# Layer normalisation of the hashed attention stage: rows normalised on ScalarE instead of VectorE

### Which function is being tuned?

```python
def _layernorm(x, axis=-1, eps=1e-05):
    m = jnp.mean(x, axis=axis, keepdims=True)
    v = jnp.var(x, axis=axis, keepdims=True)
    return (x - m) / jnp.sqrt(v + eps)
...
        Q, K, V = (heads(Wq), heads(Wk), heads(Wv))
        scale = jnp.clip(jnp.exp(logit_temp), 0.01, 20.0)
        projK = jnp.einsum('bhtd,dp->bhtp', K, planes_T).reshape(Bx, H, Tx, l_tables, k_bits)
        logitsK = jnp.einsum('bhtlk,kr->bhtlr', jnp.tanh(projK) / scale, protos_T)
        probsK = jax.nn.softmax(logitsK, axis=-1).reshape(Bx, H, Tx, s)
        bucket_K = jnp.einsum('bhts,bhtd->bhsd', probsK, K)
        bucket_V = jnp.einsum('bhts,bhtd->bhsd', probsK, V)
        scores = jnp.einsum('bhtd,bhsd->bhts', Q, bucket_K) / jnp.sqrt(jnp.float32(dim))
        attn = jax.nn.softmax(scores, axis=-1)
        out = jnp.einsum('bhts,bhsd->bhtd', attn, bucket_V)
        out = out.transpose(0, 2, 1, 3).reshape(Bx, Tx, D)
        return out @ Wo.T + bo
...
    x = _layernorm(x + _L3_attn_ref(x, L3_attn_Wq, L3_attn_Wk, L3_attn_Wv, L3_attn_Wo, L3_attn_bo, L3_attn_planes_T, L3_attn_protos_T, L3_attn_logit_temp), axis=-1)
```

### Which lines change?

VectorE computed `(acc - mean) * rstd` for each of the four tiles of a group. Now ScalarE computes `rstd * acc + offset` with an Identity activation for each tile, at the end of its own step 2, behind the two tanh activations. GpSimd makes `-mean`, and after the root `offset = -mean * rstd`, with one more semaphore between root and offset.

```diff
@@ -1208,6 +1208,9 @@
         y_done, summed, biased = sem("y_done"), sem("summed"), sem("biased")
         dve_step, pre, pre_pe, pre_mask, pre_act = sem("dve_step"), sem("pre"), sem("pre_pe"), sem("pre_mask"), sem("pre_act")
 
+        norm_root_made = sem("norm_root_made")
+        minus_mean = sb("minus_mean", [P, TILES])
+        offset = sb("offset", [P, TILES])
         wqs = sb("wqs", [P, P])
         wkp = sb("wkp", [P, 4 * P])
         ob = sb("ob", [P, P])
@@ -1277,9 +1280,12 @@
                     pool.wait_ge(norm_stats, g + 1)
                     if g:
                         pool.wait_ge(norm_done, g)
-                    pool.tensor_tensor(core.var_eps[:], core.meanvar[:, :, 1], core.eps[:], ALU.add).then_inc(norm_eps, 1)
+                    pool.tensor_tensor(core.var_eps[:], core.meanvar[:, :, 1], core.eps[:], ALU.add)
+                    pool.tensor_scalar(minus_mean[:], core.meanvar[:, :, 0], -1.0, None, ALU.mult).then_inc(norm_eps, 1)
                     pool.wait_ge(norm_eps, g + 1)
-                    pool.tensor_tensor(core.rstd[:], core.var_eps[:], core.minus_half[:], ALU.pow).then_inc(norm_rstd, 1)
+                    pool.tensor_tensor(core.rstd[:], core.var_eps[:], core.minus_half[:], ALU.pow).then_inc(norm_root_made, 1)
+                    pool.wait_ge(norm_root_made, g + 1)
+                    pool.tensor_tensor(offset[:], minus_mean[:], core.rstd[:], ALU.mult).then_inc(norm_rstd, 1)
 
                 for n, step in sections:
                     if unit_last(n, step) is not None:
@@ -1559,6 +1565,14 @@
                     act.wait_ge(projected, g + 1)
                     act.copy(feat(g), bank[:, 0, :]).then_inc(turned_out, 1)
 
+                def norm(g):
+                    act.wait_ge(norm_stats, g + 1)
+                    act.wait_ge(norm_rstd, g + 1)
+                    for t in range(TILES):
+                        last = act.activation(core.x_tok[:, g * TILES + t, :], core.acc[:, t, :], ACT.Identity,
+                                              bias=offset[:, t:t + 1], scale=core.rstd[:, t:t + 1])
+                    last.then_inc(norm_done, 1)
+
                 def keys_copy(n):
                     act.wait_ge(keys_turned, n + 1)
                     if n:
@@ -1616,6 +1630,8 @@
                         query_out(project_at(n, step))
                     if hash_at(n, step) is not None:
                         hash_tanh(hash_at(n, step))
+                    if (n, step - 1) in output_at:
+                        norm(output_at[n, step - 1])
                     if (n, step) in turn_at:
                         store(turn_at[n, step])
 
@@ -1715,14 +1731,6 @@
                         last = dve.bn_aggr(core.meanvar[:, t, :], core.stats[:, t, :])
                     last.then_inc(norm_stats, 1)
 
-                def norm(g):
-                    dve.wait_ge(norm_stats, g + 1)
-                    dve.wait_ge(norm_rstd, g + 1)
-                    for t in range(TILES):
-                        last = dve.tensor_scalar(core.x_tok[:, g * TILES + t, :], core.acc[:, t, :], core.meanvar[:, t, 0:1],
-                                                 core.rstd[:, t:t + 1], ALU.subtract, ALU.mult)
-                    last.then_inc(norm_done, 1)
-
                 for n, step in sections:
                     if unit_at(n, step) is not None:
                         corner_max(unit_at(n, step))
@@ -1741,8 +1749,6 @@
                         values_copy(kv_at(n, step))
                     if (n, step) in output_at:
                         residual(output_at[n, step])
-                    if (n, step - 1) in output_at:
-                        norm(output_at[n, step - 1])
 def ternary_ffn(core, name, w, out):
```

### What does the profiler show before the change?

One profiled execution on the slowest core, in us unless ns is written; L12 is line 12 of the kernel. 1 busy time (PEld: TensorE's weight loads), 2 busy tenths in 40 slices (PEclk: granted clock), 3 DMA queues, 4 the chain that ended last, 5 costly groups with the idle time before them and its releaser, 6 DMA issues. The chain is left out here.

```text
span 2373.6 us, 50075 instructions
## 1 busy us (share of the span) xinstructions
PE 2061.2 (87%) x20550; PEld 1642.7 (69%) x20550; DVE 1429.3 (60%) x3461; ACT 815.3 (34%) x1312; POOL 730.0 (31%) x939
## 2 busy tenths in 40 slices
PE   5888887899997999997999968887788887679998
PEld 3656665788885777776888866765566665448887
DVE  4556654555555445445777766736999999543443
ACT  1333333322221333333222212232344444355553
POOL 1444445101111222215655543322444444200000
PEclk7999989899998999997999988887799998879999
DMA  3000000000001000001011000000000000000000
GB/s 118 2 2 2 2 2 2 1 1 1 1 1 54 2 2 2 2 2 54 19 36 35 20 31 19 1 1 1 1 2 2 2 2 2 2 1 5 10 10 14
DMA packets 16994, 27.71 MB, mean 12 GB/s; under 512 B 3057, under 2 KB 12796, under 8 KB 15743
## 3 DMA queue, kind: packets, MB, share of 16 engines
q1 hardware_dynamic: 16766, 24.51, 3.2%
HBM read 22.41 MB, written 2.10 MB: 10 GB/s over the span
## 5 line engine op out<-in xcount | busy, mean ns | idle before, releaser
L1038 DVE TENSOR_REDUCE a_smax<-bank 128x2 f32<-128x320 f32 (+2 forms) x512 | 232.4, 517 | 188.8 <-PE bank L776 188.7
L427 DVE TENSOR_TENSOR m_hid<-m_silu,bank 128x512 f32<-128x512 f32 x256 | 175.7, 687 | 225.6 <-PE bank L256 167.0
L322 ACT ACTIVATE m_silu<-bank 128x512 f32<-128x512 f32 x256 | 153.1, 598 | 446.7 <-PE bank L256 446.7
L265 PEld LDWEIGHTS bank<-wide,m_hid 128*128 128x128 f32 x2048 | 268.0, 193 | 25.7 <-DVE m_hid L427 6.9
L265 PE MATMUL bank<-wide,m_hid 128*128 128x128 f32 x2048 | 273.5, 277 | 5.6 <-DVE m_hid L427 5.6
L935 ACT ACTIVATE a_prob<-bank 128x768 f32<-128x768 f32 (+1 forms) x256 | 179.8, 754 | 273.2 <-PE bank L811 273.1
L254 PE MATMUL bank<-m_x_hi,m_w_hi 128*128 128x512 f32 x512 | 225.9, 441 | 1.1 <-DVE m_w_lo L409 1.1
L256 PE MATMUL bank<-m_x_hi,m_w_lo 128*128 128x512 f32 x512 | 204.1, 399 | 0.0
L255 PE MATMUL bank<-m_x_lo,m_w_hi 128*128 128x512 f32 x512 | 202.6, 396 | 0.0
L1261 POOL TENSOR_TENSOR a_corner<-a_corner,a_csum 128x1024 f32<-128x1024 f32 x64 | 123.6, 1932 | 235.3 <-DVE a_csum L1670 235.3
L805 PE MATMUL bank<-a_qf,a_kz 32*128 32x160 f32 (+2 forms) x2048 | 130.7, 344 | 34.0 <-DVE a_smax L1038 28.6
(11 more groups left out here) (402 smaller groups left out, 4401.4 us busy)
## 6 DMA issues: line engine op xcount, KB each, us to landing
wide<-in_m_w SPq DMA_DIRECT2D x6, 1024.0 KB, 6.8
fold_wst<-in_f_up SPq DMA_DIRECT2D x9, 512.0 KB, 4.0
fold_wst<-in_f_down SPq DMA_DIRECT2D x9, 512.0 KB, 4.9
x_tok<-in_x SPq DMA_DIRECT2D x4, 512.0 KB, 6.1
wide<-in_f_h SPq DMA_DIRECT2D x2, 1024.0 KB, 7.5
out<-x_tok SPq DMA_DIRECT2D x8, 256.0 KB, 2.3
wide<-in_f_w SPq DMA_DIRECT2D x3, 256.0 KB, 2.9
w_l_wqkv<-in_l_wqkv SPq DMA_DIRECT2D x2, 192.0 KB
```

Of the source, the lines that this page charges most:

```text
L265: last = pe.matmul(bank[:, DOWN + nth % 2, t * P:(t + 1) * P], hid[:, k % 2, t * P:(t + 1) * P], w2[:, f, :], start=(f % FT == 0 and t == ...
L322: act.activation(silu[:, k % 2, :], bank[:, UP1 + k % 2, :], ACT.Silu).then_inc(silu_done, 1)
L427: dve.tensor_tensor(hid[:, k % 2, :], silu[:, k % 2, :], bank[:, UP3 + k % 2, :], ALU.mult).then_inc(hid_done, 1)
L1038: last = dve.tensor_reduce(smax[:, s, qt, h:h + 5:4], bank[:, b:b + 2, c:c + keys], AX_X, ALU.max)
```

### How fast was the old version?

| | before |
|---|---|
| median of 3 runs | 2375.91 us |
| the profiled execution | 2375.37 us |
| its span in the profile | 2373.6 us |
| busy: TensorE matmul / VectorE / ScalarE / GpSimd | 87% / 60% / 34% / 31% |
| normalisation at L1722, first and last start | 1808.4 us, 2106.7 us |
| its 32 instructions: shortest / median / longest | 249 / 335 / 2021 ns |

### What did the forecast say?

The prediction took VectorE to bound the hashed stage. Seven groups at 2.61 us save 18 us, TensorE takes back 2 us, leaving 16 us: 2360 us, between 2354 and 2369.

### Faster or slower?

Run time stayed within half a per cent, down by 0.47%.

The changed kernel takes 2368.1 us (median of 5 runs, 2364.16 to 2368.36); the kernel before, over its 5 runs, 2380.83 us (2372.58 to 2380.99). The ratio is 0.9953 with a 95% interval of [0.9934, 0.9971], so the change saves about 11 us, between 7 and 16. The profiled execution took 2365.79 us, with a span of 2364.1 us.

The account below looks back on a forecast made before the run.

Parts of the forecast that it names:

- VectorE bounds the stage: Hashed stage: VectorE, busy 38.39 of 40 us, is the limit; work taken from its in-order queue comes off the period.
- 2.61 us a group: VectorE's queue in an even section: removing one group's normalisation frees 2.61 us.
- Seven of the eight groups lie in the dense part: Hashed stage: seven of eight groups save 2.61 us each, 18 us together.
- The last group is in the drain, I count nothing: End of the stage: one group's work is a chain on either engine, so no gain or loss was counted.
- wait for nobody: GpSimd: two operations on 128x4 add 0.4 us, but the root begins six microseconds ahead of use, so nobody waits.
- Four activations in ScalarE's gap: ScalarE, ahead of its copy: four added activations take 1.5 us and fit into 1.96 us of idle time.
- at most 0.37: ScalarE: one tile's activation takes at most 0.37 us, the time of a copy of 128x256, twice as wide.
- TensorE takes 2 us back: TensorE, 83% busy, its pieces between waits closer together: takes back 0.3 us a group, 2 us in all.
- The feared slower case: ScalarE: activations of 1 us each or a function table change delay exponentials, adding 8 x 2 us, 2392 us; slower had chance 0.03.

Follow-up runs that it names:

- one tile on VectorE: Kernel before, with VectorE normalising only the first of each group's four tiles, the other three left unnormalised: 2364.29 us, ratio 0.9940.

### Why was the prediction right in its mechanism and wrong in its size?

**The main cause.** The change saves about 11 us because VectorE, the fullest engine of the hashed stage, lost 2.69 us of its in-order queue (1.58 of them a wait on GpSimd) in each of five groups of sequences, those that are normalised while VectorE still has corner work (the maxima, subtractions and sums of the softmax over the buckets). In that part, the dense part, its busy time went from 224.01 to 210.60 us, and that part's length from 252.26 to 238.10 us. With ScalarE normalising only those five groups the same part took 238.43 us; with ScalarE normalising only the other three it took 252.24 us, as before. The other three groups fall into the drain, the end of the pipeline, where VectorE is busy 19.40 of 56.09 us.

**VectorE bounds the stage: right, for the dense part.** The prediction read this from 38.39 busy us in 40, and the time followed its queue: 13.41 us less busy time, 14.16 us less length. It is not one for one in every group: the five gained between 1.79 and 3.71 us, and in the changed kernel two groups with equal VectorE time took 48.81 us at a TensorE clock of 0.97 and 50.15 at 0.93.

**2.61 us a group: right.** This is what one group's normalisation cost VectorE. It was read as the distance of two starts with the normalisation (3.08 us) less that without (0.47 us). After the change the distance is 0.47 us. What the prediction did not see is that most of the 2.61 us was no work. With the normalisation put ahead of the corner sums, still on VectorE, the four tiles took 1.11 us in place of 2.69, and the kernel 2370.75 us against 2378.07: 7 of the 11 us were to be had by moving four instructions, on the same engine, away from a GpSimd operation that one of them waited for.

**"Seven of the eight groups lie in the dense part": wrong, and this is the step that failed.** I multiplied one group's saving by seven; five groups lie there. In the kernel before, the corner work of VectorE starts for the last time at 2020.6 us, and the statistics of groups 5, 6 and 7 come at 2052.8, 2086.9 and 2103.2 us. The pipeline does a sequence's corners three sections ahead of its queries and normalises its group four sections behind them, so three of eight groups are normalised after the last corners. The number of groups was in the code, and in the starts of the line, whose spacing falls from 52 to 34 and 16 us. That is 2 x 2.61 = 5.2 us too much.

**"The last group is in the drain, I count nothing": mis-sized.** Three groups are, and the drain took 2.21 us longer: 0.67, 0.53 and 1.01 us from group 5 on. With only these three on ScalarE it took 57.09 us against 55.47, 1.62 us longer, and nothing of that came between groups 5 and 6 (34.08 us against 34.09). So the 0.67 us are not shown to come from the change: TensorE's clock was 0.50 there for 6 us in the changed kernel, 0.78 in the other two. For group 7, GpSimd's minus-mean and offset, which "wait for nobody" in the dense part, lie on the chain (0.49 us), and ScalarE's four tiles take 0.52 us longer to the store than VectorE's.

**Four activations in ScalarE's gap: right in the dense part, in part by luck.** They take 1.64 us, a little over the estimate of 1.5, and the idle time ahead of the next copy went from 1.96 to 0.43 us. A single one takes 0.481 us (median), not "at most 0.37", which I took from a copy twice as wide; that neighbours overlap made up for it. In group 6, in the drain, there was no such gap: ScalarE waited 4.38 us for GpSimd's offset, and the copy of the attention behind it came 4.81 us after the statistics where it had come 1.80 us after them. The Trainium skill, "ScalarE: Activation LUTs", section "What ACT_TABLE_LOAD costs", gives 186 ns plus 0.833 ns per element and about 93 ns for each of scale and bias when it is a pointer, so an estimate by it for 128 elements is 186 + 107 + 2 x 93 = 479 ns, and it says that neighbours overlap by about 93 ns. The trace agrees: 481 ns, and four in 1.64 us, where 4 x 481 - 3 x 93 is 1.65.

**"TensorE takes 2 us back": did not happen.** VectorE's idle time in the dense part went from 28.25 to 27.50 us. What the profile puts down to a wait there is all for TensorE, 24.6 us before and 23.7 us after. So TensorE does end last at times, but the change did not make that longer. When the same four instructions were only moved ahead on VectorE, it did take 1.9 us back (8.69 us less busy time, 6.77 us less length).

**The sum.** Forecast: -18.3 + 2 = -16.3 us. Measured in the two profiles, from the first statistics to the last store: -11.95 us. The 4.3 us between them are two groups too many (5.2) and the drain (2.2), less the 2.0 that TensorE did not take and 1.1 that the five groups gave beyond 5 x 2.61. With the two groups put right and all else left as it was, the forecast would have been -11.1 us, close to the measured one, but only because the drain and TensorE's share cancel: that would have been luck. The measured 2368.1 us still lie inside the stated 2354 to 2369, at their edge. The rest of the distance from 2360 us is not in the stage as the profiles show it: 2375.91 us, from which I subtracted, is the median of three runs that lie 8 us apart, and 15 later runs of the same kernel had 2378.07 us. In the two profiles the hashed stage starts at 1626.0 and 1628.7 us, after the same code.

**The feared slower case** (1 us for each activation, or a change of the function table, holding up ScalarE's exponentials)**: did not come about.** Neither 1 us for an activation nor a change of the function table is in the timeline; in the dense part the four start right behind the tanh and ScalarE is idle for 0.43 us after them, until its next copy.

### What carries over to other kernels?

Before multiplying a saving by a count, list the starts of the line and see in how many of them the engine is still the limit; in a software pipeline the late pieces of the last groups run in the drain, where a shift to a slower engine costs. Look at shortest, median and longest of one line on VectorE: where the longest of equal instructions is eight times the shortest, look at what GpSimd does in that time, and move the instruction before moving it to another engine. The best of what was measured splits by group: ScalarE where VectorE is full, VectorE in the drain: from the first statistics to the last store 293.88 us, against 295.78 with all groups on ScalarE and 307.73 with all on VectorE as before. The whole executions do not separate the first two (2367.07 and 2368.1 us), and some 0.7 of the 1.90 us between them lies between groups 5 and 6, where TensorE's clock differed.

### What did the runs show of the hardware?

- A tensor_scalar of 128x128 in single precision on VectorE, 0.25 to 0.35 us by itself, took 2.015 us when it started together with a GpSimd tensor_tensor on 128x1024 (1.93 us), and 1.21 us beside one on 128x512 (1.26 us, started 0.13 us earlier than it), ending just behind it both times (0.09 and 0.08 us). The profile shows this as busy time. An instruction started 0.16 us ahead of the GpSimd operation was not held up (0.25 us), nor was a maximum read from the matmul banks beside it (1.16 us). By the Trainium skill, "SBUF — State Buffer", section "Who interferes with whom", VectorE and GpSimd share a pair of ports; where a VectorE instruction runs in a two-port mode, as a tensor_scalar can, whoever issues first has the pair for its whole instruction and the other is blocked, while a tensor_reduce on this chip never contends. The traces agree for VectorE. That the tensor_scalar ran in such a mode is not shown by a run here, and a wait of GpSimd for the tile ahead of it is not to be seen either (its operation took 1.93 us with 0.09 us of overlap, and as long in the kernel where no tile ran beside it).
- An Identity activation with scale and bias per partition, 128x128, took 0.481 us on ScalarE, and a plain copy of 128x256 from the matmul banks 0.37 us.
- Two neighbouring groups of the changed kernel with the same 612 matmuls and equal VectorE time (46.78 and 46.74 us) took 48.81 us at a mean granted TensorE clock of 0.97 and 50.15 us at 0.93. With one tile on VectorE it was the other way round, 50.42 us at 0.93 and then 48.80 at 0.97. What sets the clock in a group is not shown.
- Parts of the stage that ran the same code repeated within 0.1 us in some kernels (252.26 and 252.24 us; 55.47, 55.46 and 55.45 us) and within 0.6 us in others (238.10 and 238.43 us; 57.68 and 57.09 us), while whole executions of one kernel lay up to 8 us apart and the stage's start moved between 1624.4 and 1629.6 us over the six profiles. Where in the seven stages ahead that comes from stays open.
